# Diagonal score blocks masked by a VectorE addition out of PSUM instead of a ScalarE copy and a GpSimd mask

## What was changed

A constant tile `future` (0 on and below the diagonal, -3e38 above) is made once. VectorE adds it to a diagonal unit straight out of psA and writes the sum into the SBUF buffer; the maxima are taken from there as before. The ScalarE copy and the GpSimd mask of scores are gone. TensorE, which waited for the copy, waits for the addition. In VectorE's list the addition stands one step behind the scores, where the maxima of the other units stand.

```diff
@@ gpsimd, once
+            pool.memset(future[:, :], 0.0)
...
+            pool.affine_select(out=future[:, :], in_=future[:, :], compare_op=ALU.is_ge, fill=-3.0e38, base=0,
+                               pattern=[[-1, P]], channel_multiplier=1).then_inc(s_future, 1)
@@ gpsimd
-            def diagonal(a, p):
-                pool.wait_ge(s_dc, HP * a + p + 1)
-                pool.sem_inc(s_seen, 1)
-                d = diag[p % 2][:, :, :, :].rearrange("p e n t -> p (e n) t")
-                pool.affine_select(out=d, in_=d, compare_op=ALU.is_ge, fill=-3.0e38, base=0,
-                                   pattern=[[0, 2 * NT], [-1, P]], channel_multiplier=1).then_inc(s_dk, 1)
@@ scalar
-            def diagonal(a, p):
-                u = 5 * (p // 2) + 2 * (p % 2)
-                act.wait_ge(s_s, NS * a + u + 1)
-                if past(a) or p > 1:
-                    act.wait_ge(s_dm, HP * a + p - 1)
-                act.activation(diag[p % 2][:, :, :, :].rearrange("p e n t -> p e (n t)"), psA[:, :, :],
-                               ACT.Copy).then_inc(s_dc, 1)
@@ vector
+            def diag_mask(a, p):
+                dve.wait_ge(s_s, NS * a + 5 * (p // 2) + 2 * (p % 2) + 1)
+                dve.sem_inc(s_seen, 1)
...
+                dve.tensor_tensor(diag[p % 2][:, :, :, :].rearrange("p e n t -> p (e n) t"),
+                                  psA[:, :, :].rearrange("p e (n t) -> p (e n) t", t=P),
+                                  future[:, None, :].to_broadcast([P, 2 * NT, P]), ALU.add).then_inc(s_dk, 1)
...
-                            if step == UNIT_AT[u] + 1 and u % 5 not in (0, 2):
-                                off_max(a, u)
+                            if step == UNIT_AT[u] + 1:
+                                if u % 5 in (0, 2):
+                                    diag_mask(a, heads(u // 5, u % 5 // 2))
+                                else:
+                                    off_max(a, u)
@@ tensor
-                    pe.wait_ge(s_dc, HP * a + 2 * g + (v + 1) // 2)
+                    pe.wait_ge(s_dk, HP * a + 2 * g + (v + 1) // 2)
```

More of the change, by code:

```diff
@@ L80, in layer_kernel @@
         diag = [sb(f"diag{n}", [P, 2, NT, P], f32) for n in range(2)]
+        future = sb("future", [P, P], f32)
         rm_off = sb("rm_off", [P, 2, HP, NT], f32)
@@ L150, in layer_kernel @@
         s_off = sem("max_off_diagonal")
-        s_dc = sem("diagonal_copied")
         s_dk = sem("diagonal_masked")
+        s_future = sem("future_mask_ready")
         s_dm = sem("max_diagonal")
@@ L442, in iteration @@
                     for u in range(NS):
[L443 to L447, removed]
+                        if step == UNIT_AT[u] and b is not None:
+                            triangle(b, 1 - par, u)
                     if c is not None and step == Y_STATS_AT[-1] + 2:
@@ L547, in iteration @@
                     for u in range(NS):
[L548 to L552, removed]
+                        if step == UNIT_AT[u] and b is not None:
+                            exp(b, 1 - par, u)
                     if b is not None:
@@ L751, in off_max @@
                                       ALU.max).then_inc(s_off, 1)
+            def diag_mask(a, p):
+                dve.wait_ge(s_s, NS * a + 5 * (p // 2) + 2 * (p % 2) + 1)
+                dve.sem_inc(s_seen, 1)
+                if not past(a) and p == 0:
+                    dve.wait_ge(s_future, 1)
+                dve.tensor_tensor(diag[p % 2][:, :, :, :].rearrange("p e n t -> p (e n) t"),
+                                  psA[:, :, :].rearrange("p e (n t) -> p (e n) t", t=P),
+                                  future[:, None, :].to_broadcast([P, 2 * NT, P]), ALU.add).then_inc(s_dk, 1)
             def diag_max(a, p):
```

## What the kernel has to compute

```python
q, k, v = split_heads(h @ Wq + bq), split_heads(h @ Wk + bk), split_heads(h @ Wv + bv)   # h = layernorm(x)
att = einsum('bhtd,bhsd->bhts', q, k) * (1.0 / sqrt(Dh))
att = where(causal[None, None], att, -inf)
att = softmax(att, axis=-1)
o = einsum('bhts,bhsd->bhtd', att, v)
x = x + layernorm(o @ Wo + bo) * gamma + beta
x = x + ffn(layernorm(x))      # 512 -> 1024 -> 1024 -> 256, signs of k0, k1, k2, relu * 2 between
```

## Where the time went without the edit

| what | value |
|---|---|
| median time, 3 runs | 1514.47 us |
| profiled execution: its time / its span | 1513.94 us / 1512.2 us |
| TensorE busy | 1307.5 us, 86% of the span |
| VectorE busy | 914.3 us, 60% |
| ScalarE busy | 815.4 us, 54% |
| GpSimd busy | 501.5 us, 33% |
| chain that ended last, by engine | TensorE 50%, VectorE 16%, issue 12%, ScalarE 9%, DMA 7% |
| ScalarE copy of the diagonal units | 128 times, 131.1 us in all, mean 1024 ns |
| GpSimd mask of them | 128 times, 140.6 us in all, mean 1099 ns |
| VectorE maxima of them | 128 times, 154.7 us in all, mean 1209 ns |

### Its profile

One profiled execution on the slowest core, in us unless ns is written; L12 is line 12 of the kernel. 1 busy time (PEld: TensorE's weight loads), 2 busy tenths in 40 slices (PEclk: granted clock), 3 DMA queues, 4 the chain that ended last, 5 costly groups with the idle time before them and its releaser, 6 DMA issues.

```text
span 1512.2 us, 28386 instructions
## 1 busy us (share of the span) xinstructions
PE 1307.5 (86%) x9810; PEld 637.4 (42%) x9810; DVE 914.3 (60%) x1717; ACT 815.4 (54%) x1108; POOL 501.5 (33%) x776
## 2 busy tenths in 40 slices
PE   3356668899999989999999989999989989999998
PEld 1122233344443545344443535444443535444554
DVE  6644565665766675666766576666756576663351
ACT  2235455665747565665746565665746565566331
POOL 4244251523424151523424151523424151524110
PEclk9665769999999999999999999999999999999999
DMA  3110301203030302203030402203030401111200
GB/s 107 57 59 16 115 15 68 57 30 116 16 124 15 130 15 86 54 30 116 15 124 15 130 15 80 60 30 115 16 124 15 125 21 69 55 45 50 72 15 14
DMA packets 69267, 91.87 MB, mean 61 GB/s; under 512 B 11180, under 2 KB 40460, under 8 KB 69132
## 3 DMA queue, kind: packets, MB, share of 16 engines
q1 hardware_dynamic: 69132, 90.04, 18.4%
HBM read 36.97 MB, written 25.69 MB: 41 GB/s over the span
## 4 chain that ended last, share of the span: by engine, by line
PE 50%; DVE 16%; issue 12%; ACT 9%; DMA 7%; SPq 4%; POOL 1%; DVEq 0%; ACTq 0%; POOLq 0%
PE psC L1085 14%; PE psV L1033 10%; DMA x_in<-in_L_attn_x 6%; PE psA L940 5%; PE psC L1069 5%; PE psA L958 4%; DVE rm_off L749 4%; PE psC L1098 3%; PE psV L1049 3%; DVE rm_diag L756 3%; DVE rm_off L746 2%; ACT probs L503 2%; ACT y L484 2%; PE psB L1015 2%; SPq L310 1%
## 5 line engine op out<-in xcount | busy, mean ns | idle before, releaser
L503 ACT ACTIVATE probs<-psB,exp_scale 128x1024 f32<-128x1024 f32 x320 | 355.4, 1111 | 185.1 <-PE psB L1015 183.7
L1085 PE MATMUL psC<-h1h,w 128*128 128x512 f16 x1024 | 390.5, 381 | 7.4 <-issue 7.4
L1085 PE MATMUL psC<-h1l,w 128*128 128x512 f16 x1024 | 388.1, 379 | 0.0
L424 POOL TENSOR_SCALAR_AFFINE_SELECT probs<-probs 128x256 f32<-128x256 f32 (+1 forms) x448 | 196.5, 452 | 380.1 <-ACT probs L503 380.0
L432 POOL TENSOR_SCALAR_AFFINE_SELECT diag<-diag 128x1024 f32<-128x1024 f32 x128 | 140.6, 1099 | 509.5 <-ACT diag L511 508.0
L511 ACT ACTIVATE diag<-psA 128x1024 f32<-128x1024 f32 x128 | 131.1, 1024 | 204.6 <-PE psA L958 204.0
L746 DVE TENSOR_REDUCE rm_off<-psA 128x2 f32<-128x768 f32 x128 | 122.4, 956 | 148.5 <-PE psA L958 148.4
L958 PE MATMUL psA<-kS,qS 64*128 64x128 f16 (+2 forms) x1792 | 134.6, 255 | 78.9 <-DVE rm_off L747 37.0
L803 DVE SCALAR_TENSOR_TENSOR h2l<-psC,h2h 128x512 f16<-128x512 f32 x128 | 87.9, 687 | 184.3 <-ACT h2h L536 184.3
L1085 PEld LDWEIGHTS psC<-h1h,w 128*128 128x128 f16 x1024 | 99.7, 97 | 149.2 <-issue 61.5
L1033 PE MATMUL psV<-probs,vv 128*32 128x512 f32 (+3 forms) x2048 | 160.8, 457 | 1.6 <-POOL probs L424 1.2
(11 more groups left out here) (135 smaller groups left out, 1745.8 us busy)
## 6 DMA issues: line engine op xcount, KB each, us to landing
outs<-osum SPq DMA_DIRECT2D x64, 256.0 KB, 2.1
x_in<-in_L_attn_x SPq DMA_DIRECT2D x16, 512.0 KB, 8.3
qS<-qkh SPq DMA_DIRECT2D x32, 256.0 KB
kS<-qkh SPq DMA_DIRECT2D x32, 256.0 KB, 2.4
att<-outs SPq DMA_DIRECT2D x32, 256.0 KB
rsum<-recips SPq DMA_DIRECT2D x32, 256.0 KB
x<-in_L_attn_x SPq DMA_DIRECT2D x16, 512.0 KB, 6.7
out<-x SPq DMA_DIRECT2D x32, 256.0 KB, 2.2
```

Source lines behind the costliest of these rows:

```text
L424: last = pool.affine_select(out=d, in_=d, compare_op=ALU.is_ge, fill=0.0, base=0, pattern=[[0, d.shape[1]], [1, P]], channel_multiplier=-1)
L503: act.activation(probs[:, slot(par, u), :, :], psB[:, :, :], ACT.Exp, scale=exp_scale[:, 0:1]).then_inc(s_exp, 1)
L1085: last = pe.matmul(c_bank(KF + m), w1[:, k, m * P:(m + 1) * P], h1[part][:, k, :], start=(k == 0 and part == 0), stop=(k == KF - 1 and par ...
```

## On the chip

The edit cost 1.5% of the run time.

The kernel with the change takes 1535.99 us (median of 4 runs, 1531.20 to 1541.28), beside 1513.55 us before: a ratio of 1.0148, 95% interval 1.0106 to 1.0189. It is slower by about 22 us. The profiled execution took 1531.20 us, the least of the four, with a span of 1529.2 us: 17.0 us more than the span before.

What follows compares the result with a forecast made beforehand. TensorE was taken to bound the kernel, busy nearly all of an iteration. A loss of 25 us less a gain of 15 made it about 10 us slower: 1523 us, range 1497 to 1548.

Steps and rivals of the forecast that it cites:

- The addition's length: VectorE's addition of 1024 columns out of PSUM: about 1.2 us each, 155 us more, VectorE from 914 to about 1070 us.
- The gain on ScalarE: TensorE's waits for the diagonal copy, 16.2 us, and ScalarE's exponential, 12.5 us: perhaps 15 us of both won.
- The loss early in the iteration: Additions fill VectorE's idle time early in each iteration, delaying off-diagonal maxima and norms: 1 to 2 us each, say 25.
- The other side: VectorE's idle time absorbs additions; shorter ScalarE queue advances exponentials, relu, norms: about 1495 us; chance 0.30 for over 0.3% faster.

## Looking back

### Why the prediction was right, and where it was off

The main cause of the measured loss is the place of one of eight additions in VectorE's in-order list. The second addition of an iteration stands behind the layer-norm statistics of the next row's input, which wait for that row's load; TensorE, which in the kernel before waited only for a ScalarE copy that nothing held up there, now waits for it, 13 times for 1.8 to 6.6 us, 39.7 us in all, and the divisions of the attention output behind it come about 1 us later (11.72 us after the load's issue in the median, 10.65 before). Made for this head pair alone (16 of 128 units), the change took 1534.81 us; made for the other seven pairs, 1512.82 us; the kernel before takes about 1514.5 us and the full change 1535.99 us. With the statistics put behind that addition in the list and all 128 additions kept, the kernel took 1515.1 us: neither the wait nor the later divisions are left there (10.46 us). How much of the loss each of the two carries was not measured apart.

The Trainium skill, "PSUM — Partial Sum Buffer", section "Engine vs sequencer instructions", says that the queues of ScalarE, VectorE and GpSimd are strictly first in, first out. The trace agrees: the addition's scores began at 705.44 us and VectorE was idle for 1.78 us before 708.28, yet the addition began only at 709.28, behind the statistics.

Point by point:

- *Direction and range.* Slower was forecast, 1523 us with 1497 to 1548; 1536 was measured. The direction held and the size, about 10 us, was half of the 22 us.
- *The addition's length.* About 1.2 us was forecast; 1217 ns was measured, and VectorE went to 1051 us where 1070 was said.
- *The gain on ScalarE.* About 15 us of the waits for the copy and the exponential was forecast. The waits for the exponential did vanish (12.5 to 0.2 us). But the waits for the copy were only changed for waits for the addition: with seven pairs moved these were 34.7 us, against 16.2 us for all eight copies before. And the 16.2 us were no running cost: all 18 of these waits lie in the first 240 us, while the stages fill, and none in the iterations after. This is the mis-sized term: gain and price of the seven harmless pairs cancel, and the net is -1.7 us, no difference within the noise (ratio 0.9990, 0.9971 to 1.0010), not -15.
- *The loss early in the iteration.* 1 to 2 us per iteration, 25 us in all, was forecast; 1.26 us per iteration was measured in the full change, and with the one pair alone the loss is 20 us. The stretch and the size were right. The mechanism was named only in part: the forecast had VectorE run out of idle time, so that off-diagonal maxima and norms come later. The projection that leads to the norms did come later (12.91 us after the load's issue, 11.44 before). But the waits for those maxima hardly moved (37.0 and 18.6 us to 31.7 and 19.2), and VectorE stood idle right before the late addition. It lacked no time; it was held at the wrong place in its list, by a load. So the size fits in part by luck: it was reckoned from how full VectorE becomes, and the seven additions that fill it as well cost nothing on balance.
- *The other side.* VectorE's idle time would take up the additions, it was said, and the shorter ScalarE queue would show. It did take up seven of the eight, but the relief of ScalarE did not show in the time (1512.82 us with the seven pairs, beside 1514.55).

What stays open: how much the ScalarE relief is worth by itself. A kernel that kept the copies and gave VectorE one more operation per diagonal unit took 1552.4 us, 38 us over the kernel before, but that operation stood behind the same load as well and collided with GpSimd in SBUF, so the difference to the change is not the relief alone. Nor was the kernel before run with the statistics in the later place.

### What to carry to other kernels

When work is moved to another engine, ask for each instance what stands just ahead of it in that engine's list and what that waits for; busy shares do not show it. Before an addition that frees a buffer for TensorE, put nothing that waits for a DMA: here putting four statistics behind the addition won back all of the 21 us. And when a move costs time, undo it for one place at a time: one of eight instances carried all of it.

### What was not expected of the hardware

A VectorE operation with both operands in SBUF and the GpSimd mask slowed each other. In a kernel that kept the copies and masks and gave VectorE 128 more operations of 128x1024 on a constant, these took 1206 ns at least, 1224 in the median and up to 2097, mean 1332 ns, and the GpSimd mask of the same size rose from a mean of 1099 ns in the kernel before to 1453 ns. The 113 masks that ran at the same time as such an operation took 1501 ns in the mean, the 15 others 1094 ns. The addition of the change, which reads one operand from PSUM, stayed between 1206 and 1226 ns in all 128 instances, and the GpSimd masks of the probabilities beside it (128x256) kept their mean of 421 ns. The Trainium skill, "SBUF — State Buffer", section "SBUF: two separate sides", says that a VectorE operation with two SBUF inputs and a GpSimd operation that reads SBUF take turns at one pair of ports, the later one blocked for the whole of the other. The rows agree that both grow where they run together; that the later one stands still for the whole of the other, they do not show.
